# Three stages of a twelve-layer kernel: neighbouring groups in flight together, expert weights applied ahead of the down product

## What was changed

In the three stages the loop over groups is written out. Normalisation, turning, routing or set-up of group g+1, and the last products of group g-1, are placed at fixed points within the loop of group g, with doubled buffers. In the expert stages the routing weights are split into three BF16 parts, turned, and spread over 128 partitions by one BF16 product for each expert; VectorE multiplies the inner values by them, and all down products add up in one PSUM bank with the channels as rows. The sum is turned back once a group. Normalisation and most PSUM copies go from VectorE to ScalarE. The test-time layer takes the bias and the subtraction of v into its accumulating products. The four-expert stage has its sum of X and Z on GpSimd. The core of the diff:

```diff
@@ -2808,32 +2808,61 @@
+    expert_of = np.zeros((3, E, E, 128), np.float32)
+    for e in range(E):
+        expert_of[:, e, e, :] = 1.0
+    expert_of = np.concatenate([expert_of.reshape(3 * E, E * 128), np.zeros((1, E * 128), np.float32)], 0)
...
+            def split(g):
...
+                for k in range(3):
...
+                    nc.vector.tensor_copy(half16[k][:, :, :], src[:, :, :])
+                    dve.drain()
+                    last = nc.vector.tensor_copy(parts[:, :, k * E:(k + 1) * E], half16[k][:, :, :])
+                    if k < 2:
+                        dve.drain()
+                        nc.vector.tensor_tensor(rest[:, :, :], src[:, :, :], parts[:, :, k * E:(k + 1) * E], ALU.subtract)
+                        src = rest
+                last.then_inc(chosen.sem, 1)
...
+            def weigh(g, e):
+                dve.wait_ge(spread_made.sem, spread_made.at(g, e))
+                dve.wait_ge(hidden_ready.sem, hidden_ready.at(g, e))
+                if g >= 1 or e >= 2:
+                    dve.wait_ge(y_made.sem, y_made.at(g, e - 2))
+                nc.vector.tensor_tensor(h[e % 2][:, :], hidden[e % 2][:, :], spread_ps[e % 2][:, 0:TOK], ALU.mult).then_inc(h_ready.sem, 1)
...
+            for g in range(GROUPS):
+                for e in range(S):
+                    if e < E:
+                        weigh(g, e)
+                    if g + 1 < GROUPS and 5 <= e < 13:
+                        route(g + 1, e - 5)
+                    if g >= 1 and e == 3:
+                        add_output(g - 1)
+                    if g + 2 < GROUPS and e == 13:
+                        statistics(g + 2)
+            add_output(GROUPS - 1)
...
+            def spread(g, e):
+                if e == 0:
+                    pe.wait_ge(choice_ready.sem, choice_ready.at(g))
+                if e >= 2:
+                    pe.wait_ge(h_ready.sem, h_ready.at(g, e - 2))
+                elif g >= 1:
+                    pe.wait_ge(h_ready.sem, h_ready.at(g - 1, E - 1))
+                nc.tensor.matmul(spread_ps[e % 2][:, 0:TOK], expert_of[:, e * 128:(e + 1) * 128], choice16[g % 2][:, :], start=True, stop=True).then_inc(spread_made.sem, 1)
+            def ahead(g, e):
+                if e >= S:
+                    g, e = g + 1, e - S
+                if g < GROUPS:
+                    up(g, e)
                     if e < E:
...
+                        spread(g, e)
...
+            def down(g, e):
+                if e == 0:
+                    if g >= 1:
+                        pe.wait_ge(yT_ready.sem, yT_ready.at(g - 1))
...
+                nc.tensor.matmul(acc_ps[:, 0:TOK], w2[:, e, :], src[:, :], start=False, stop=(e == E)).then_inc(y_made.sem, 1)
...
+            for g in range(GROUPS):
+                for e in range(S):
+                    ahead(g, e + 2)
+                    down(g, e)
+                    if g >= 1 and e == 1:
+                        turn_y(g - 1)
+                    if g + 1 < GROUPS:
+                        if e == 1:
+                            turn_x(g + 1)
+                        elif e == 4:
+                            make_logits(g + 1)
+                        elif e == 12:
+                            turn_choice(g + 1)
+            turn_y(GROUPS - 1)
...
+            def relu(g, e):
+                act.wait_ge(up_made.sem, up_made.at(g, e))
...
+                nc.scalar.activation(hidden[e % 2][:, :], up_ps[e % 2][:, 0:TOK], ACT.Relu, bias=w("b1")[:, e:e + 1]).then_inc(hidden_ready.sem, 1)
...
@@ -2958,89 +3207,263 @@
+            def weigh(g, k):
+                dve.wait_ge(silu_ready.sem, silu_ready.at(g, k))
+                dve.wait_ge(up_made.sem, up_made.at(g, k))
+                nc.vector.tensor_tensor(product[k % 2][:, :], silu[k % 2][:, :], up_ps[k % 2][:, 0:TOK], ALU.mult).then_inc(up_read.sem, 1)
+                dve.drain()
+                dve.wait_ge(spread_made.sem, spread_made.at(g, k // J))
+                if g >= 1 or k >= 2:
+                    dve.wait_ge(y_made.sem, y_made.at(g, k - 2))
+                nc.vector.tensor_tensor(h[k % 2][:, :], product[k % 2][:, :], spread_ps[:, 0:TOK], ALU.mult).then_inc(h_ready.sem, 1)
...
+            for g in range(GROUPS):
+                for k in range(SLOTS):
+                    weigh(g, k)
+                    if g >= 1 and k == 2:
+                        add_output(g - 1)
+                    if g + 1 < GROUPS and 6 <= k < 10:
+                        route(g + 1, k - 6)
+                    if g + 2 < GROUPS and k == 10:
+                        statistics(g + 2)
...
+            for g in range(GROUPS):
+                for k in range(SLOTS):
+                    ahead(g, k + 2)
+                    if k % J == J - 1 and k + 1 < SLOTS:
+                        spread(g, (k + 1) // J)
+                    elif k == SLOTS - 1 and g + 1 < GROUPS:
+                        spread(g + 1, 0)
+                    down(g, k)
+                    if g >= 1 and k == 1:
+                        turn_y(g - 1)
+                    if g + 1 < GROUPS:
+                        if k == 3:
+                            turn_x(g + 1)
+                        elif k == 5:
+                            make_logits(g + 1)
+                        elif k == 9:
+                            turn_choice(g + 1)
...
@@ -3688,108 +4119,244 @@
+            def set_up(g, part):
...
+                    if g >= 2:
+                        dve.wait_ge(out_made.sem, out_made.at(g - 2))
+                    nc.vector.tensor_scalar(gram[s][:, :, :], members(s_ps[1], T), 1.0, None, ALU.add)
+                    nc.vector.scalar_tensor_tensor(answer[s][:, :, :], members(s_ps[2], T), 1.0, mask("ttt_answer"), ALU.add, ALU.mult)
+                    nc.vector.tensor_tensor(group(X, g), group(X, g), members(s_ps[0], C), ALU.add)
+                elif part == 1:
+                    dve.drain()
+                    nc.vector.tensor_tensor(inv[s][0][:, :, :], gram[s][:, :, :], mask("ttt_join_lower_0"), ALU.mult)
+                    nc.vector.tensor_tensor(invT[s][0][:, :, :], gram[s][:, :, :], mask("ttt_join_upper_0"), ALU.mult)
+                    nc.vector.tensor_tensor(joinT[s][:, :, :], gram[s][:, :, :], mask("ttt_join_upper_1"), ALU.mult)
+                else:
+                    dve.drain()
+                    nc.vector.tensor_tensor(inv[s][0][:, :, :], mask("unit"), inv[s][0][:, :, :], ALU.subtract)
+                    nc.vector.tensor_tensor(invT[s][0][:, :, :], mask("unit"), invT[s][0][:, :, :], ALU.subtract).then_inc(setup_ready.sem, 1)
...
+            def level(g, l, i):
+                s, a, b = g % 2, (l - 1) % 2, l % 2
+                us, k = pair(i), at_level(l, i)
+                if l + 1 < L:
+                    dve.wait_ge(joined_made.sem, joined_made.at(g, k))
+                    nc.vector.tensor_tensor(joinT[s][:, us, :], gram[s][:, us, :], mask(f"ttt_join_upper_{l + 1}", 2), ALU.mult)
+                dve.wait_ge(product_made.sem, product_made.at(g, k))
+                product, productT = halves(i)
+                nc.vector.tensor_tensor(inv[s][b][:, us, :], inv[s][a][:, us, :], product, ALU.subtract)
+                nc.vector.tensor_tensor(invT[s][b][:, us, :], invT[s][a][:, us, :], productT, ALU.subtract).then_inc(level_ready.sem, 1)
+                dve.drain()
...
+            for g in range(GROUPS):
+                ahead = g + 1 < GROUPS
+                for l in range(1, L):
                     for i in range(2):
...
+                        level(g, l, i)
+                        if g >= 1 and (l, i) == (2, 0):
+                            add_output(g - 1)
+                        if ahead and l >= 4 and i == 0:
+                            set_up(g + 1, l - 4)
+                if g + 2 < GROUPS:
+                    statistics(g + 2)
+            add_output(GROUPS - 1)
...
+            for g in range(GROUPS):
+                ahead = g + 1 < GROUPS
+                for l in range(1, L):
                     for i in range(2):
...
+                        join(g, l, i)
+                    if g >= 1:
+                        if l == 1:
+                            solve(g - 1)
+                        elif l == 2:
+                            answer_with(g - 1)
+                    if ahead:
+                        if l == 1:
+                            turn_x(g + 1)
+                        elif l == 2:
+                            make_qk(g + 1)
+                        elif l == 3:
+                            make_first(g + 1, range(0, 2), False)
+                        elif l == 4:
+                            make_first(g + 1, range(2, U), True)
                     for i in range(2):
...
+                        multiply(g, l, i)
+            solve(GROUPS - 1)
...
+            def copy_joined(g, l, i):
+                act.wait_ge(joined_made.sem, joined_made.at(g, at_level(l, i)))
+                if g >= 1 or l >= 2:
```

(190 more changed lines are left out.)

660 lines of the change are left out of this document (434 added, 226 removed).

## What the kernel has to compute

```python
def _L0_ffn_ref(x, ...):
    shared = jax.nn.relu(xt @ sW1 + sb1) @ sW2 + sb2
    probs = jax.nn.softmax(xt @ router_W + router_b, axis=-1)
    top_p, top_i = jax.lax.top_k(probs, 3)
    cw = jnp.zeros((n, 15)).at[jnp.arange(n)[:, None], top_i].set(top_p)
    h = jax.nn.relu(jnp.einsum('nd,edh->neh', xt, eW1) + eb1)
    ye = jnp.einsum('neh,ehd->ned', h, eW2) + eb2
    return shared + jnp.einsum('ned,ne->nd', ye, cw)

def _L2_attn_ref(in_seq, theta_K, theta_V, theta_Q, W0, b0):
    def step(carry, kvq):                 # scanned over the tokens
        W, b = carry
        k, v, q = kvq
        g = 2.0 / d_h * (W @ k + b - v)
        W, b = W - 0.01 * jnp.outer(g, k), b - 0.01 * g
        return (W, b), W @ q + b
```

## Where the time went without the edit

| | us |
|---|---|
| time before, median of 3 (lowest, highest) | 4859.39 (4851.07, 4861.86) |
| profiled execution, its own time | 4859.67 |
| its span | 4857.9 |
| TensorE busy | 3994.1 (82%) |
| VectorE busy | 2709.5 (56%) |
| ScalarE busy | 1798.6 (37%) |
| GpSimd busy | 991.8 (20%) |
| granted TensorE clock over the span | 0.885 |

### Its profile

How to read it: one execution, slowest core, us unless ns; L and a number is a source line. 1 busy time by engine, 2 the same in 40 slices (tenths; PEclk the granted TensorE clock), 3 DMA queues, 4 the chain that set the end, 5 groups by cost and what they waited for, 6 DMA issues and landing times. The chain is left out here.

```text
span 4857.9 us, 72084 instructions
## 1 busy us (share of the span) xinstructions
PE 3994.1 (82%) x24476; PEld 2122.8 (44%) x24476; DVE 2709.5 (56%) x6288; ACT 1798.6 (37%) x2747; POOL 991.8 (20%) x971
## 2 busy tenths in 40 slices
PE   5767799999986659999977787787668699999994
PEld 2334344444445533444434555544334344444442
DVE  5655666656645546666635544334546555555546
ACT  2254244444432114555533320123445244444433
POOL 5846222221200021111103200000026201001001
PEclk9889799999997758999988887687789699999996
DMA  1000110111000020000000000121000000000000
GB/s 41 0 6 1 34 36 26 29 31 31 26 29 5 8 24 11 11 11 11 8 21 1 3 0 2 22 55 30 16 9 1 34 21 20 20 29 20 20 17 7
DMA packets 121006, 88.27 MB, mean 18 GB/s; under 512 B 104734, under 2 KB 110174, under 8 KB 119774
## 3 DMA queue, kind: packets, MB, share of 16 engines
q1 hardware_dynamic: 120798, 85.55, 6.6%
HBM read 64.14 MB, written 20.86 MB: 17 GB/s over the span
## 5 line engine op out<-in xcount | busy, mean ns | idle before, releaser
L1956 DVE TENSOR_REDUCE L_cross_score_max_parts<-L_cross_scores 128x1 f32<-128x512 f32 (+1 forms) x1344 | 815.3, 652 | 562.1 <-PE L_cross_scores L2105 553.8
L2222 ACT ACTIVATE L_cross_expsT<-L_cross_scoresT 128x800 f32<-128x800 f32 x768 | 608.4, 835 | 741.8 <-PE L_cross_scoresT L2122 741.6
L2122 PE MATMUL L_cross_scoresT<-L_cross_q,L_cross_keys 64*128 64x400 f32 x3072 | 616.3, 510 | 32.5 <-DMA L_cross_q<-L_cross_max_by_tile 30.4
L2131 PE MATMUL L_cross_attended<-L_cross_expsT,L_cross_z 128*64 128x400 f32 x3072 | 600.1, 512 | 0.0
L2479 DVE TENSOR_REDUCE L_cross_score_max_parts<-L_cross_scores 128x1 f32<-128x512 f32 (+1 forms) x672 | 410.3, 652 | 208.8 <-PE L_cross_scores L2581 202.1
L2714 ACT ACTIVATE L_cross_expsT<-L_cross_scoresT 128x800 f32<-128x800 f32 x352 | 275.6, 834 | 281.3 <-PE L_cross_scoresT L2596 281.3
L2122 PEld LDWEIGHTS L_cross_scoresT<-L_cross_q,L_cross_keys 64*128 64x128 f32 x3072 | 284.8, 189 | 180.1 <-issue 65.0
L2105 PE MATMUL L_cross_scores<-L_cross_keys_half,L_cross_q_half 64*128 64x512 f16 (+1 forms) x1344 | 338.7, 378 | 28.4 <-DVE L_cross_score_max_parts L1956 18.7
L2131 PEld LDWEIGHTS L_cross_attended<-L_cross_expsT,L_cross_z 128*64 128x64 f32 x3072 | 186.5, 136 | 230.5 <-issue 185.7
L2105 PEld LDWEIGHTS L_cross_scores<-L_cross_keys_half,L_cross_q_half 64*128 64x128 f16 x1344 | 92.1, 93 | 433.2 <-DVE L_cross_score_max_parts L1956 298.0
L174 POOL TENSOR_TENSOR L_cross_x_norm_rstd<-L_cross_x_norm_var_eps,_cross_x_norm_minus_half 100x1 f32<-100x1 f32 x48 | 26.8, 558 | 946.0 <-DVE L_cross_x_norm_var_eps L147 946.0
(11 more groups left out here) (657 smaller groups left out, 6823.9 us busy)
## 6 DMA issues: line engine op xcount, KB each, us to landing
L_cross_keys_in_dram<-L_cross_keys SPq DMA_DIRECT2D x16, 768.0 KB, 3.5
L_cross_keys<-L_cross_keys_in_dram SPq DMA_DIRECT2D x16, 768.0 KB
L_cross_ctxT<-ctx_cols SPq DMA_DIRECT2D x32, 361.0 KB, 4.1
L_cross_ctx<-ctx_rows SPq DMA_DIRECT2D x32, 352.0 KB
L_cross_z_in_dram<-L_cross_z SPq DMA_DIRECT2D x16, 384.0 KB, 4.7
L_cross_z<-L_cross_z_in_dram SPq DMA_DIRECT2D x16, 384.0 KB
weights<-L_self_weights_in SPq DMA_DIRECT2D x2, 1218.0 KB, 6.7
weights<-L_experts_weights_in SPq DMA_DIRECT2D x1, 2306.5 KB, 9.2
```

The costliest lines, as they stand in the source:

```text
L1956: nc.vector.tensor_reduce(top3[:, at, k:k + 1], s_ps[s][:, 0:width], AX.X, ALU.max).then_inc(s_read.sem, 1)
L2122: last = nc.tensor.matmul(t_ps[n % 2][:, s, 0:GROUP], keys[i][on, c * 128:(c + 1) * 128], q[i][on, f * GROUP:(f + 1) * GROUP], start=True, ...
L2131: last = nc.tensor.matmul(o_ps[64 * s:64 * s + 64, 0:GROUP], z[i][:, c, 0, :], p[n % 4][:, s, :], start=(c == 0), stop=(c == STEPS_UNIT - 1))
L2222: nc.scalar.activation(p[n % 4][:, :, :], t_ps[n % 2][:, :, 0:GROUP], ACT.Exp, scale=scale).then_inc(exp_done.sem, 1)
```

## On the chip

Faster: a run takes 1.1% less time than it did.

| | us |
|---|---|
| time after, median of 4 (lowest, highest) | 4808.82 (4800.37, 4816.31) |
| time before, runs beside these, median of 4 | 4860.62 (4851.07, 4874.58) |
| ratio after to before, 95% interval | 0.9887 (0.9870 to 0.9904) |
| profiled execution after, its own time; its span | 4811.65; 4809.5 |

A forecast was written before the change was run, and what follows sets the result against it. Order of work, not one engine, was taken to bound the three changed stages. Savings of 50, 18 and 70 us sum to 138; 7 kept back for uncounted code and stalls gives 4728 us, range 4690 to 4785.

The forecast's parts named there:

- Stretches these to some 26 us a group: Test-time layer: the next group's set-up, put between levels, lengthens a group's 17 us of levels to some 26 us.
- The level of 2.85 us: Test-time layer before the change: a level takes 2.85 us, 17 us a group, the base of the stage's forecast.
- An expert keeps two products as long as before and gains a short BF16 one: about 1.5 us: Fifteen experts: TensorE's two products keep their length and a short BF16 product is added, about 1.5 us an expert.
- The whole term for the fifteen experts: Fifteen-expert stage: head 21, four groups of 27, three times 5 and tail 4 make 148 us, 50 less.
- Three times 5 us for group changes: Fifteen experts: three times 5 us allowed for group changes and for routing pieces that hold VectorE.
- Four experts: Four-expert stage: head 16, four groups of 27, stalls and a tail of 13 make 137 us, 18 less.
- The way to slower: Uncovered ScalarE and VectorE passes: 3.3 us an expert, four-expert slots likewise, no test-time gain, about 4930 us; slower had chance 0.03.

## Afterwards

### Why the prediction was right on the direction and wrong on the size

**Main cause.** The kernel gained because groups of the test-time layer now overlap, and so do those of the two expert stages: 29, 17 and 17 us by the traces. With the test-time groups put back one after another, everything else kept, that stage took 201.4 us instead of 167.2 (195.8 before) and the kernel 4831.8 instead of 4808.8. For the expert stages no run puts the groups back; there TensorE's idle time fell from 58.5 to 31.7 us (fifteen experts) and from 29.9 to 19.6 us (four experts), which is where overlap would show. The kernel gained 52 and not 132 us because a group in flight with its neighbour takes longer than was counted, in three ways: waits that the order of the queues leaves, stretches at half clock, and a third product for each expert. Moving the normalising earlier and leaving spreads out show the first and the third; the size of the second is read from traces and no run sets it apart.

**"Stretches these to some 26 us a group" (test-time layer): the step that failed most.** Three groups of 26, a last one of 19 and a tail of 6 make 103 us from the first join on. They took 38.2, 38.2, 40.8 and 25.4, together 142.6; the head was 24.6 where 23 was said. The level of 2.85 us was read in a stretch with one group alone, and the next group's work was added as if it fitted between.

- Order: in the changed kernel normalising stands ahead of the copies of level 1 in ScalarE's queue, and a set-up piece between two pairs of a level in VectorE's; TensorE is idle 42.8 us of 167.2. With the normalising earlier it was idle 32.8, with the set-up pieces behind the pairs as well 31.5: that second move took 5.8 us of waits from the joins within a group and put 4.7 on the first joins of the groups.
- Clock: the four groups ran at 0.72, 0.83, 0.83 and 0.94. An estimate from these figures, (1 − clock) × length, is 10.7 + 6.5 + 6.9 + 1.5 = 26 us at most. With both edits the stage took 147.7 us at 0.86, and the groups 32.1, 31.6, 33.7 and 25.8; by the same estimate at most 12 us of those are clock. So of the 19.4 us that the groups fell, some 14 may be clock; but the same code took 9.6 us more in one trace than in another at a lower clock, so how much of it the edits brought isn't shown.
- Waits that stay: with both edits a middle group took 31.6 us at a clock of 0.95, TensorE idle for 5.3 of them, 3.1 before joins within the group and 2.15 before the first join of the next one. TensorE's work isn't what was short in the 26: with unused products in the gaps a middle group at a clock of 1.00 took 31.7 us, TensorE busy for 29.0, and without the 5.6 us of unused products an estimated 23.4 are left. No ordering tried here removes these waits.

The Trainium skill, "TensorE: Matmul & The Clock Gate", section "What's actually happening", has two states of the clock, 1.2 and 2.4 GHz, and no steady level between. The traces agree: with the spreads left out, an FP32 product of 400 columns starts 0.67 us after the last at the full clock, and 1.34 us in the first stretch of the fifteen experts. A clock of 0.80 is a share of time at each.

**"An expert keeps two products as long as before and gains a short BF16 one: about 1.5 us": a term that was mis-sized.** An expert takes 1.81 us. With thirteen of fifteen spreads left out it took 1.34 and the stage 162.5 instead of 181.7 us. So the new down product is indeed shorter than the four that it replaces (an expert of 1.34 against 1.55 us), but a spread of 0.27 us costs 0.47: the FP32 products beside it go from 0.67 to 0.77 us. In the changed kernel the load of the BF16 weights and that of the down product start in the trace at the same time as their products; before, the first load of a down product started 0.33 us ahead of it.

The whole term for the fifteen experts was 148 and the stage took 181.7. From the start to the first product of b2 (the bias of the down products) it took 31.7 us, where 21 were put for the head: the first up product starts after 22.3 us, but 9.4 more pass at the half clock with the first spreads, 3.3 of them a wait for ScalarE's copy of the turned routing weights. The three groups after that took 40.9, 41.0 and 39.3, where 27 and 5 for the change make 32; the last one 28.8. Of the 25 us too many in the three groups, some 15 × (1.81 − 1.5) = 4.7 a group, 14 in all, are the expert's period, and (1 − 0.89) × 41 = 4.5 a group, 13 in all, are by the estimate above the half clock; the two are about as much as was missing. "Three times 5 us for group changes" has no term for these stretches at half clock. With the normalising of the group after next moved into the middle of the loop the stage took 168.3 us, and the kernel 4783.6, ratio 0.9825 (0.9808 to 0.9843) against 0.9887 (0.9870 to 0.9904): the place of the normalising in these two stages, the fifteen experts and the test-time layer, was worth some 0.6% of the kernel.

In the fifteen experts ScalarE's wait at a change of groups is a matter of a queue kept in order: it stood 1.77 us waiting for GpSimd's part of the normalising, and an activation whose product had ended at 1584.78 us started behind it at 1587.10. The Trainium skill, "Perfetto Trace Analysis", section "Tensor Engine Instruction (MATMUL, LD_WEIGHTS)", says the same of the queues: ScalarE and VectorE work strictly in order, while TensorE's queue may pull a weight load ahead of products in flight. The trace agrees for ScalarE by these times.

**Four experts.** 137 was said and 138.3 measured, TensorE at 0.94 of the clock instead of 0.86. The sum held, and so did its two halves as the trace shows them: up to the first gate product (the first product of an expert's slot) 15.1 us, where 16 were put for the head, and from there to the end 123.2, where four groups of 27 and 13 for stalls and a tail make 121. No run tries the parts on their own.

**The way to slower.** Two passes between an expert's products, if not covered, would have made 3.3 us an expert. They are covered: products follow each other without a wait, and VectorE is busy for 77 of 181.7 us.

**Still open.** Why the clock falls where it does. The same code of the test-time layer took 167.2 us at 0.80 in one trace and 176.8 at 0.73 in another, idle 42.8 and 41.7 us. Filling gaps with products cut the idle time from 31.5 to 22.1 us, raised the clock of the second group from 0.95 to 1.00, but the first had 0.76 instead of 0.84, and the stage took 152.9 us instead of 147.7, in traces of executions of 4784.4 and 4767.9 us; the timed medians are alike, 4778.1 and 4777.2.

### What to carry to other kernels

The sum of both groups' work on the busiest engine is only a floor for a stage that is to be overlapped: here an estimated 23.4 us a middle group, where 31.6 us were the best measured. The rest is priced queue by queue in program order: what stands ahead of the copy or subtraction on which that engine waits, and whether moving it only moves the wait. A period read where one group runs alone at the full clock leaves out both these waits and the clock. A small product in another type put between large ones is to be priced with what it does to its neighbours, here 0.47 us for 0.27.

### What the runs showed of the hardware

The clock fell also with TensorE never idle. Windows of the fifteen experts after (start and end, length, busy us and instructions of TensorE, its weight loads, VectorE, ScalarE and GpSimd, then the granted clock, DMA share and GB/s):

```profile
1518.00:1524.00 6.00, 6.00 (x22) 2.80 (x21) 1.71 (x3) 2.66 (x5) 0.00 (x0) 1.00 0.01 3
1524.00:1528.00 4.00, 4.00 (x18) 2.55 (x19) 1.71 (x7) 0.85 (x2) 0.00 (x0) 0.91 0.00 0
1528.00:1532.00 4.00, 4.00 (x9) 1.36 (x8) 2.40 (x8) 0.90 (x2) 0.00 (x0) 0.67 0.01 2
```

Between 1523.38 and 1525.50 stand the eight router products of 15 columns, four of them with a depth of one row; some 2 us behind them the granted clock falls, and the up product at 1527.58 is followed after 1.47 us instead of 0.77. In the next two groups, too, the 4 us behind these products have a clock of 0.57 and 0.67, with TensorE busy throughout. Busy by the profile is thus no guard against the half clock.

The small products alone don't bring it on. With thirteen of fifteen spreads left out, the same eight products stand in the same place, and the clock behind them is 1.00 in all three groups:

```profile
1523.73:1527.73 4.00, 4.00 (x13) 2.21 (x13) 3.21 (x12) 1.77 (x4) 0.00 (x0) 1.00 0.00 2
1559.14:1563.14 4.00, 4.00 (x14) 2.37 (x14) 3.55 (x12) 1.73 (x4) 0.00 (x0) 1.00 0.00 0
1597.16:1601.16 4.00, 4.00 (x14) 2.37 (x14) 3.54 (x12) 1.72 (x4) 0.00 (x0) 1.00 0.00 0
```

And with the spreads in place but the normalising and set-up moved it is 1.00, 0.69 and 1.00 in the three groups. So the fall goes with the spreads between the FP32 products in some groups and not in others; its cause stays open.
